# One program per engine for both feed-forward layers, and 16 score products a tile in the first block's banded attention

### Which function is being tuned?

```python
def block_a(x):      # 16 heads of 8, window 32 to either side, beside a linear attention
    h = layernorm(x)
    lin = linear_attention(h @ wq_lin + bq_lin, h @ wk_lin + bk_lin, h @ wv_lin + bv_lin)
    win = window_attention(h @ wq_loc + bq_loc, h @ wk_loc + bk_loc, h @ wv_loc + bv_loc, rel_bias)
    gate = sigmoid(relu(concat(lin, win, h) @ wg1 + bg1) @ wg2 + bg2)
    return (gate * lin + (1 - gate) * win) @ wo + bo + x

def layer(x, wqkv, qs, ksc, wo, lg, lb, w1, b1, w2, b2):     # 8 heads of 64, windows of 64
    q, k, v = split(shift_token(x) @ wqkv)
    q, k = rotary_xpos(l2norm(q) * qs, l2norm(k) * ksc)
    x = x + local_attention(q, k, v) @ wo    # each window sees itself and the one before
    h = layernorm(shift_token(x)) * lg + lb
    a, g = split(h @ w1 + b1)
    return x + (a * gelu(g)) @ w2 + b2

def ffn(x):
    for l in range(2):
        x = layer(x, *weights[l])
    return x

x = x + block_a(layernorm(x))
x = x + ffn(layernorm(x))
x = x + block_b(layernorm(x))
x = x + ffn(layernorm(x))
```

### What does the change do?

The six phases of one application's two layers become one block: each engine has one list with the same steps per tile, and the last steps of one stage are mixed with the first of the next. The block's tiles share memory: eight PSUM banks are named by stage, and the probabilities, their transposes, the shifted values and the outputs of attention lie in tiles of the projection. Waits at the first tiles of a stage guard what was the barrier's. In the first block the queries of four masked heads lie beside each other, so that one product of 128 query columns (four heads by 32 rows) with 96 keys replaces four; the bias table has one row per partition and group of heads, and the outermost 32 columns of the first and last tile are masked by a scalar.

```diff
@@ -478,12 +480,11 @@
             def score(t):
 
                 wait(pe, k.added, 2 * t)
-                for i in range(4):
-                    for b in range(4):
-                        at = t * P + b * W
-                        for q in range(4):
-                            last = pe.matmul(psS[part(b), q, i * N:(i + 1) * N], g.qm[part(q), i, at:at + W],
-                                             g.klocT[part(q), at:at + N], start=True, stop=True)
+                for b in range(4):
+                    at = t * P + b * W
+                    for q in range(4):
+                        last = pe.matmul(psS[:, q, b * N:(b + 1) * N], g.qm[part(q), 4 * t + b].rearrange("p i r -> p (i r)"),
+                                         g.klocT[part(q), at:at + N], start=True, stop=True)
                 last.then_inc(k.scored, 1)
 
+            def turn(run, u, q):
+                base = run * NT
+                pe.wait_ge((kb.evened_pool, kb.evened_dve)[q], u + 1 + base)
+                if u == 0:
+                    pe.wait_ge((kq.q_kept, kq.k_kept)[q], NT + base)
+                wait(pe, (kb.kept_dve, kb.kept_act)[q], u, base)
...
@@ -503,7 +504,7 @@
                     pe.wait_ge(k.v_moved[t // 4], 80)
                 for h in range(H):
                     for b in range(4):
-                        last = pe.matmul(out3[part(b), h, :], pts[0:N, t % 2, h, part(b)], g.v4[0:N, b, t, h, :],
+                        last = pe.matmul(out3[part(b), h, :], pts[0:N, t % 2, h // 4 * 4 + b, part(h % 4)], g.v4[0:N, b, t, h, :],
                                          start=True, stop=True)
                 last.then_inc(k.weighed, 1)
 
...
@@ -535,14 +536,13 @@
                 cut = slice(8 * half, 8 * half + 8)
                 dve.wait_ge(k.scored, t + 1)
                 wait(dve, k.exped, 4 * (t - 2) + 2 * half + 2)
-                ins = dve.tensor_tensor(biased[:, t % 2, cut].rearrange("p (q i) n -> p q (i n)", q=2),
-                                        psS[:, 2 * half:2 * half + 2, 0:4 * N],
-                                        g.relb[:, cut].rearrange("p (q i) n -> p q (i n)", q=2), ALU.add)
-                ins.then_inc(k.added, 1)
+                four = biased[:, t % 2, cut].rearrange("p (q b) n -> p q b n", q=2)
+                dve.tensor_tensor(four, psS[:, 2 * half:2 * half + 2, 0:4 * N].rearrange("p q (b n) -> p q b n", b=4),
+                                  bc(g.relb[:, 2 * half:2 * half + 2], 2, 4), ALU.add).then_inc(k.added, 1)
                 if t in (0, NT - 1):
                     dve.wait_ge(k.added, 2 * t + half + 1)
-                    dve.tensor_tensor(biased[:, t % 2, cut], biased[:, t % 2, cut], bc(g.edge[:, min(t, 1), :], 1, 8), ALU.add)\
-                       .then_inc(k.edged, 1)
+                    outside = four[:, :, 0, 0:HALO_A] if t == 0 else four[:, :, 3, N - HALO_A:N]
+                    dve.tensor_scalar(outside, outside, NEG, None, ALU.add).then_inc(k.edged, 1)
 
             def negate(t, half):
 
...
-        g.qm = m.sb("qm", [P, 4, S])
+        g.qm = m.sb("qm", [P, S // A_BLOCK, 4, A_BLOCK])
         g.klocT = m.sb("klocT", [P, S + 2 * HALO_A])
         g.qlinT = m.sb("qlinT", [P, S])
         g.winT = m.sb("winT", [P, S])
         g.KV = m.sb("KV", [P, D])
         g.KS = m.sb("KS", [P, P])
-        g.relb = m.sb("relb", [P, A_HEADS, A_SPAN])
-        g.edge = m.sb("edge", [P, 2, A_SPAN])
+        g.relb = m.sb("relb", [P, 4, A_SPAN])
         g.hmask = m.sb("hmask", [P, 4])
         ln = m.sb("ln", [P, 2])
         loaded, padded = m.sem("loaded"), m.sem("padded")
...
-def f_qkv_phase(nc, prefix, g, k, run, loads, loaded):
...
-def f_band_phase(nc, prefix, g, k, run):
...
-def f_mlp_phase(nc, prefix, g, k, run, loads, loaded, times):
...
+T_BANK, V_BANK, X_BANK, R_BANK = 0, 1, (2, 4), 6
+S_BANK, O_BANK, W_BANK, PT_BANK = (0, 2), 4, 5, 6
+A_BANK, B_BANK, C_BANK, F_BANK = 0, 1, 2, 5
+U_BANK = ((3, 6), (7, 4))
+
+
+def f_layers_phase(nc, prefix, g, dram, app, k):
...
+        probs = part[:].rearrange("p s (h n) -> p s h n", h=H)
+        pts = sq[:].rearrange("p (h n) -> p h n", h=H)
+        vs = rot[:].rearrange("p a n -> p (a n)").rearrange("p (r n) -> p r n", n=F_INNER)
+        ots = kn[:, 0, :].rearrange("p (c n) -> p c n", c=4)
+        half = (slice(0, W), slice(W, P))
+        psT, psV, psO, psW = ps[:, T_BANK], ps[:, V_BANK], ps[:, O_BANK], ps[:, W_BANK]
+        psR, psP = ps[:, R_BANK:R_BANK + 2], ps[:, PT_BANK:PT_BANK + 2]
+        psX = [ps[:, at:at + 2] for at in X_BANK]
+        psS = [ps[:, at:at + 2] for at in S_BANK]
+        psA, psB, psC, psF = ps[:, A_BANK], ps[:, B_BANK], ps[:, C_BANK], ps[:, F_BANK]
         block = ctx.enter_context(nc.Block())
...
+            for layer, run in layers:
+                base = run * NT
+                wait(sp, km.added, base)
+                for dst, src in f_later_loads(g, dram, layer):
+                    sp.dma_start(dst, src).then_inc(k.later_loaded, 16)
+                sp.wait_ge(kq.padded, app + 1)
+                sp.wait_ge(kq.v_ready, NT + base)
+                sp.wait_ge(kq.turned, NT + base)
+                for u in range(NT):
+                    wait(sp, kb.weighed, u - V_RING + 1, base)
+                    sp.dma_start(vs[half[1], u % V_RING, :], g.V[half[0], u + 1, :]).then_inc(kb.v_moved[u % V_RING], 16)
+                    sp.dma_start(vs[half[0], u % V_RING, :], g.V[half[1], u, :]).then_inc(kb.v_moved[u % V_RING], 16)
+                if layer + 1 < F_DEPTH:
+                    sp.wait_ge(kq.qkv_done, NT + base)
+                    sp.wait_ge(kq.tab_ready, NT + base)
+                    for dst, src in f_first_loads(g, dram, layer + 1):
+                        sp.dma_start(dst, src).then_inc(k.first_loaded, 16)
+
...
+        @block.gpsimd
+        def _(pool):
+            def tables(layer, run, t):
+                if t == 0:
+                    pool.wait_ge(k.first_loaded, n_first * (F_DEPTH * app + layer + 1))
+                wait(pool, kq.rot_part, 3 * (run * NT + max(t - 1, 0)))
+                pool.tensor_tensor(tabw[:, t % 2], g.tab[:, t], g.sc4[:], ALU.mult).then_inc(kq.tab_ready, 1)
+
+            def norms(run, t):
...
+            for layer, run in layers:
+                for i in range(NT + 2):
+                    if i < NT:
+                        tables(layer, run, i)
+                    if 2 <= i:
+                        norms(run, i - 2)
+                        scale_high(run, i - 2)
+                for u in range(NT):
+                    even(run, u)
+                for t in range(NT):
+                    spread(run, t)
 
         @block.tensor
         def _(pe):
...
+            def turn_y(layer, run, t):
+                base = run * NT
+                if layer:
+                    if t == 0:
+                        pe.wait_ge(km.hT_ready, 3 * base)
+                    pe.wait_ge(km.added, base - NT + t + 1)
+                wait(pe, kq.hT_ready, 3 * t, 3 * base)
+                pe.transpose(psT[:, 0:P], g.y[:, t, :], g.ident[:]).then_inc(kq.yT_done, 1)
+
+            def project_qkv(layer, run, t):
+                base = run * NT
+                pe.wait_ge(kq.hT_ready, 3 * t + 3 + 3 * base)
+                if t == 0:
+                    pe.wait_ge(k.first_loaded, n_first * (F_DEPTH * app + layer + 1))
+                if layer and t == 0:
+                    pe.wait_ge(km.hnT_ready, base)
+                    pe.wait_ge(km.normed, base)
+                    pe.wait_ge(km.gated, 3 * (base - 1))
+                if layer and t == 1:
+                    pe.wait_ge(km.gated, 3 * base)
+                    pe.wait_ge(km.b2_added, base)
+                wait(pe, kq.rot_part, 3 * (t - 1), 3 * base)
...
+            def score(run, u):
+                base = run * NT
+                pe.wait_ge(kq.q_kept, u + 1 + base)
+                pe.wait_ge(kq.k_kept, u + 1 + base)
                 if u == 0:
+                    pe.wait_ge(kb.rounded, 2 * (app + 1))
+                    pe.wait_ge(kq.padded, app + 1)
+                    pe.wait_ge(kq.v_ready, NT + base)
+                    pe.wait_ge(kq.hT_ready, 3 * (NT + base))
+                if u == 1:
+                    pe.wait_ge(kq.rot_part, 3 * (NT + base))
+                wait(pe, kb.exped, 2 * (u - 1), 2 * base)
...
+            def turn(run, u, q):
+                base = run * NT
+                pe.wait_ge((kb.evened_pool, kb.evened_dve)[q], u + 1 + base)
+                if u == 0:
+                    pe.wait_ge((kq.q_kept, kq.k_kept)[q], NT + base)
+                wait(pe, (kb.kept_dve, kb.kept_act)[q], u, base)
...
+            def qkv_step(layer, run, i):
+                if i <= NT:
+                    turn_y(layer, run, i - 1)
+                if 2 <= i <= NT + 1:
+                    project_qkv(layer, run, i - 2)
+                if 5 <= i:
+                    turn_qk(layer, run, i - 5)
+
+            def band_step(run, i):
                 if i < NT:
```

(201 more changed lines are left out.)

560 lines of the change are left out of this document (220 added, 340 removed).

### Where does the old version spend its time?

The page is one execution under the profiler, slowest core; times in us unless marked ns, Lnnn a source line. Parts: engine busy times, 40 slices in busy tenths (PEclk is TensorE's granted clock), DMA queues, the critical chain, the costliest instruction groups (busy, mean ns, idle before and its releaser), DMA issues. The chain is left out here.

```text
span 2557.8 us, 48888 instructions
## 1 busy us (share of the span) xinstructions
PE 2215.5 (87%) x18008; PEld 1184.0 (46%) x18008; DVE 1903.8 (74%) x2680; ACT 1729.8 (68%) x3665; POOL 1583.7 (62%) x994
## 2 busy tenths in 40 slices
PE   3677479887867999999999999999999957888797
PEld 1464247745763333333333333333333324675486
DVE  6767797687674777778878878778788649668775
ACT  3663388677752777777777777777777739777785
POOL 3000382274220999899889998899999969226622
PEclk9888799998986999999999999999999979899898
DMA  2100002001200000000000000000000010210021
GB/s 81 44 5 2 28 1 64 20 14 32 52 24 0 1 1 1 1 1 1 1 1 1 1 1 1 1 1 1 1 1 1 1 28 1 51 33 14 22 48 32
DMA packets 37699, 39.11 MB, mean 15 GB/s; under 512 B 14724, under 2 KB 26136, under 8 KB 37464
## 3 DMA queue, kind: packets, MB, share of 16 engines
q1 hardware_dynamic: 37464, 35.98, 5.7%
HBM read 15.52 MB, written 1.05 MB: 6 GB/s over the span
## 5 line engine op out<-in xcount | busy, mean ns | idle before, releaser
L1541 POOL TENSOR_TENSOR bh_acc<-bh_acc,bh_pt 128x1024 f32<-128x1024 f32 x448 | 1059.2, 2364 | 106.7 <-ACT bh_pt L1776 50.8
L1678 DVE TENSOR_REDUCE bh_mx<-bh_psM 128x2 f32<-128x1024 f32 x512 | 622.2, 1215 | 249.5 <-PE bh_psM L1574 249.5
L1776 ACT ACTIVATE bh_pt<-bh_psS 128x1024 f32<-128x1024 f32 x512 | 496.8, 1022 | 275.6 <-PE bh_psS L1589 274.8
L1601 PE MATMUL bh_psO<-bh_pt,bh_v 128*64 128x512 f32 x2048 | 495.7, 605 | 0.0
L1589 PE MATMUL bh_psS<-bh_qT,bh_kT 64*128 64x512 f32 x2048 | 484.2, 591 | 1.4 <-ACT bh_psS L1764 1.4
L1764 ACT COPY bh_psS<-bh_row 128x1024 f32<-128x1024 f32 x321 | 324.9, 1030 | 0.0
L1574 PE MATMUL bh_psM<-bh_kr,bh_qr 64*128 64x512 f32 x1024 | 268.1, 518 | 20.9 <-DVE bh_mx L1678 16.6
L1589 PEld LDWEIGHTS bh_psS<-bh_qT,bh_kT 64*128 64x128 f32 x2048 | 193.9, 186 | 142.2 <-issue 94.5
L1711 DVE COPY bh_psS<-bh_row 128x1024 f32<-128x1024 f32 x191 | 232.7, 1219 | 30.1 <-ACT bh_pt L1776 30.0
L1574 PEld LDWEIGHTS bh_psM<-bh_kr,bh_qr 64*128 64x128 f32 x1024 | 105.0, 186 | 307.1 <-issue 302.4
L1601 PEld LDWEIGHTS bh_psO<-bh_pt,bh_v 128*64 128x64 f32 x2048 | 124.2, 136 | 221.4 <-issue 203.1
(11 more groups left out here) (463 smaller groups left out, 4353.2 us busy)
## 6 DMA issues: line engine op xcount, KB each, us to landing
f_wqkv<-in_wqkv SPq DMA_DIRECT2D x6, 768.0 KB, 4.2
f00b_vs<-f_V SPq DMA_DIRECT2D x32, 128.0 KB, 2.4
f01b_vs<-f_V SPq DMA_DIRECT2D x32, 128.0 KB, 2.4
f10b_vs<-f_V SPq DMA_DIRECT2D x32, 128.0 KB, 2.4
f11b_vs<-f_V SPq DMA_DIRECT2D x32, 128.0 KB, 2.4
g_tab<-in_tables SPq DMA_DIRECT2D x1, 2048.0 KB, 9.0
f_w<-in_w SPq DMA_DIRECT2D x4, 341.0 KB
a_v<-a_v SPq DMA_DIRECT2D x8, 144.0 KB, 2.7
```

The source lines that it names most:

```text
L1541: pool.tensor_tensor(acc[:, j % 2], acc[:, j % 2], pt[:, n % RING], ALU.add).then_inc(k.summed, 1)
L1601: last = pe.matmul(psO[half[h], :], v[:, kt, gr * B_HD:(gr + 1) * B_HD], pt[:, n % RING, h, :], start=kt == 0, stop=kt == KEYS - 1)
L1678: dve.tensor_reduce(mx[:, j % 2, q, :, c], psM[:], axis=AX.X, op=ALU.max).then_inc(k.topped, 1)
L1776: act.activation(pt[:, n % RING], psS[:, 2 * (n % 2):2 * (n % 2) + 2, :], ACT.Exp).then_inc(k.exped, 1)
```

### How fast was the old version?

| what | value |
|---|---|
| time, median of 3 | 2562.07 us (2561.87 to 2562.1) |
| profiled execution: its own time, its span | 2559.6 us, 2557.8 us |
| PE busy, share of the span | 2215.5 us, 87% |
| PE weight loads | 1184.0 us, 46% |
| DVE | 1903.8 us, 74% |
| ACT | 1729.8 us, 68% |
| POOL | 1583.7 us, 62% |
| mean granted TensorE clock | 0.936 |
| 88 to 224 us, the first block's 16 tiles of banded attention: PE, DVE, ACT busy | 97.38, 91.25, 88.70 us of 136 |

### What happened to the run time?

Faster: a run takes 2.6% less time than it did.

The changed kernel takes 2496.36 us, median of 4 (2492.97 to 2497.61), against 2561.97 us before: a ratio of 0.9744, 95% interval 0.9727 to 0.9761. It is 65.6 us faster. The profiled execution took 2495.97 us, with a span of 2494.2 us, 63.6 us less than before.

A forecast was written before the change was run, and what follows sets the result against it. It took the kernel as short pipelines filled and drained behind barriers, with busy time staying and emptiness at the seams removed. Savings of 28 + 24 + 10 + 25 = 87 us gave 2475 us, range 2450 to 2503.

The forecast's parts named there:

- First block: First block's attention: a quarter of the 128 score records saves 1.3 to 2 us a tile, 22 us; masks and bias table 3.
- Attention to gated product: Seam in each layer: first statistics move under attention's drain, saving 6 us four times, 24 us.
- Gated product to next projection: Seam between layers only: 6.88 us idle goes, some 2 us given back; 5 us twice, 10 us.
- Projection to attention: Seam in each layer: tile 0's score runs under the last rotations, first exponential near 381; 7 us four times, 28 us.
- The fear that later norms would lengthen every projection tile by 1 us: Feed-forward projection, part of the slower case: later norms stretch every tile by 1 us, 64 us; chance of slower 0.02.
- the other side: Whole kernel slower: mixed stages block each other in in-order queues, shared tiles undo overlap, scores give nothing; about 2575 us, chance 0.02.

### Why the time fell, and by less than forecast

The main cause: the time fell by 65.6 us, from 2562.0 to 2496.4, because idle time at the seams between stages was filled, some 40 us net, and because the first block's attention got shorter with fewer score products and narrower masks, some 25 us. By VectorE's times, the first block gave 24.0 us, the seam from projection to attention 10.3, from attention to gated product 24.0, from gated product to the next projection 14.0; the gated products became 8.9 us longer. That is 63.4 of the 63.6 us between the spans. With the first block's part alone the kernel took 2535.5 us against 2560.8 us. The pace inside the feed-forward's projection and attention is the same to 0.1 us (the middle of attention 53.0 us in all layers, before and after).

The main cause of the shortfall: the last norms of the projection came later than forecast, and they hold up the start of attention. With GpSimd's old order put back the kernel took 2479.2 us, 17.2 us less.

The forecast was 2475 us in a range of 2450 to 2503; 2496.4 us came. The direction and the size of three of its four terms held; the fourth was far too large, and one cost was left out.

- First block, forecast 25 us (22 from scores, 3 from masks and table): 24.0 in the trace, 25.3 with this part alone. The stage from its first addition to its last output fell from 133.3 to 111.0 us. That scores lie in the chain of a tile was right: with every score product issued twice the kernel took 2505.1 us, 8.7 more, and VectorE's wait for scores rose from 8.4 to 19.2 us. The closeness of the number is partly luck. The 1.3 to 2 us a tile were worked out from a tile whose 3.6 us of scores held a pause of 1.55 us; over 16 tiles the scores shrank by 1.2 us a tile, 19.1 in sum. The kernel with doubled products shows that such time doesn't pass into the total one for one, and the stage varies by up to 9 us between kernels that have the same instructions there. The masks' additions shrank by 3.0 us of VectorE's time, as forecast; their own effect on the time wasn't tried.
- Attention to gated product, forecast 24 us: 24.0. It came from work laid under the drain, as assumed: with the barrier still gone but these steps written one after the other, the time was 2509.0 us, 12.7 more, and the wait from the last maximum to the first statistics was 11.9 us instead of 6.8. With the barrier it had been 12.8, so the barrier itself cost 0.9 us.
- Gated product to next projection, forecast 5 us in each of two places, net of 2 us for the projection that now stands ahead of the last down products: the idle 6.9 us vanished, and the gated products ahead of it grew 2.2 us more than those at the end of an application, net 9.5 us for both.
- Projection to attention, forecast 28 us: 10.3. This is the step that failed. The forecast said that GpSimd's norms come about 1 us later, a figure for which it gave no row. They came 3.9 us later: before, the last norm began 3.2 us ahead of the last rotation's end; after, 0.8 us behind it. So attention's first exponential came 4.6 us earlier in two layers and 3.2 in the other two, where 7 was forecast. GpSimd now makes the rotation table of tile t+2, which waits for VectorE's rotation of tile t, before tile t's norms. In the middle of the stage that costs nothing, since the pace stays 4.7 us a tile. At its end the later steps stand behind that norm: ScalarE's scaling, the last transposes, their copies, and in the same queues attention's first exponentials and its second score. With GpSimd's old order put back and nothing else changed, the kernel took 2479.2 us, and the stretch from the last rotation to the fifth maximum fell from 25.4 to 21.7 us on average over the layers (28.0 before the change), so this term would have been 25.2 us, close to the 28.
- TensorE's queue, where the second score stands behind the last transposes, looked like a second culprit: moving the score ahead of them left the time at 2497.4 us. ScalarE's last scaling still waits for the same norm; that this is what holds the later tiles there is argued from the order of its steps, not shown by a run of its own.
- Left out: mixing makes the first gated products slower, since their steps stand in line with attention's last ones. It costs 1.1 us in each of four layers, 4.4 us in sum; unmixed, 4.2 us came back.

The fear that later norms would lengthen every projection tile by 1 us didn't come true: 16 tiles took 75.6 us before and after. The 2575 us that the forecast gave for the other side doesn't follow from its own terms: 64 us more, with neither the overlap nor the scores giving anything, would be 2626.

At both seams the barrier is the smaller part: without it but unmixed, the start of attention (norms early) was 2.3 us a layer shorter than before, and mixing brought 4.0 us more. With the late norms nearly all of that was lost: mixed with late norms the four seams took 101.6 us in sum, against 102.8 unmixed with early norms and 86.8 mixed with early norms. Unmixed with late norms wasn't run.

### What carries over to other kernels?

A seam between two pipelines was worth here what could be laid under its drain, 4 to 5 us a layer, and the barrier was the smaller part, 1 to 2 us. Measure a seam from the last step of the old stage to a tile of the new one at full pace, not to the new stage's first instruction, which here moved by 7.8 us on average while the fifth tile moved by 2.6. When the end of a stage is made to overlap with the next, look at the slowest side engine's order: a reordering that is free at a steady pace delays the last tile, and in-order queues hand that delay to all that is mixed in behind it. A small operation repeated per tile is worth taking out only where its consumer waits for it; the view of the tile that it writes shows that wait (21.6 us here).

### What did the runs show of the hardware?

TensorE pauses between small products for a reason no semaphore explains. In the first block's attention before the change, its products stopped again and again for 0.8 to 2.4 us with "issue" as the releaser, most often after about 127 recorded products with as many weight loads, some 254 instructions, as in this row of its timeline:

```profile
162.42 0.62 PE L506 MATMUL aw_psO<-a_v,aw_pts 96*32 96x9 f32 x52 [1.73 <-issue]
```

18 such pauses of 1 us or more, 24.6 us in sum, are in the 137 us of that stage before, and 5, of 10.1 us, in the 114 us after. The Trainium skill, page "Runtime: NRT & Kernel Launch", section "Instruction fetch mechanics", says that engines refill instructions in blocks of 256 and that crossing a block is "mostly hidden". The spacing agrees with such blocks, but that the pauses are this refill is inferred from the spacing, and no run here proves it. If they are, it isn't mostly hidden in this stage, where small products follow each other fast. How much of the 24 us is fewer pauses and how much shorter scores stays open: with the products issued twice there were 4 pauses of 6.8 us in sum and the kernel was still slower. The stage also varies between the kernels that have the same instructions there: 106.0 to 115.2 us from its first addition to its last output in six executions, one of each kernel. The variation goes roughly with TensorE's granted clock in that stretch: 106.0 us at 0.90, 107.6 at 0.87, 108.9 and 111.0 at 0.85, 109.4 at 0.84, and 115.2 at 0.78. What sets the clock apart between them wasn't tried.

GpSimd's scaling takes longer in the changed order. The next two lines are from the view of the norms' tile, one layer before and both layers of the first application after (ns least, median, most):

```profile
L927 POOL TENSOR_TENSOR f00q_kn<-f00q_rot,f_rn x16: 613/614/615, 307.0 to 377.8; 128x256 f32<-128x256 f32 x16
...
L1001 POOL TENSOR_TENSOR f0l_kn<-f0l_rot,f_rn x32: 613/722/1409, 287.0 to 570.8; 128x256 f32<-128x256 f32 x32
```

It took 0.61 us always before, and 0.72 and up to 1.41 after; the 1.41 at 352.77 runs beside VectorE's sum of two SBUF tensors (352.48 to 353.71). With the old order back it took 0.61 again. The Trainium skill, page "SBUF — State Buffer", section "SBUF: two separate sides", says that a GpSimd operation and a VectorE operation with two SBUF inputs exclude each other on a shared pair of ports: the one that starts first holds it for its whole length. The 1.41 us agrees with that roughly, as it ends 0.47 us after VectorE does; why the median rose to 0.72 wasn't tried.
